# A transformer layer on eight cores: the copies of the transposed attention probabilities go from VectorE to ScalarE

## What was changed

The function v_evacs on VectorE, called between the maxima and the normalising of each slot, goes. ScalarE gets s_evacs, which does the same copies, called after the large and the small exponentials of each slot.

```diff
-            def v_evacs(gs):
-                nonlocal tg
-                h, s_ = slots[gs]
-                nP = NPH[s_]
-                for tk in range(8 * nP):
-                    v.wait_ge(tmm, tg + 1)
-                    v.tensor_copy(PT[:, tk * 512:(tk + 1) * 512],
-                                  pspt[:, (tg % 2) * 1024:
-                                       (tg % 2) * 1024 + 512]).then_inc(ptv, 1)
-                    tg += 1
...
             for gs in range(len(slots)):
                 sx_at = v_maxes(gs)
-                if gs >= 1:
-                    v_evacs(gs - 1)
                 v_finals(gs, sx_at)
                 if gs >= 1:
                     v_ctx(gs - 1)
-            v_evacs(len(slots) - 1)
             v_ctx(len(slots) - 1)
 
         @blk.scalar
         def _(s):
             pc = 0
             scoc = 0
+            tg = 0
+            slots2 = [(h, s) for h in range(NH) for s in range(4)]
+
+            def s_evacs(gs):
+                nonlocal tg
+                _, sp = slots2[gs]
+                for tk in range(8 * NPH[sp]):
+                    s.wait_ge(tmm, tg + 1)
+                    s.copy(PT[:, tk * 512:(tk + 1) * 512],
+                           pspt[:, (tg % 2) * 1024:
+                                (tg % 2) * 1024 + 512]).then_inc(ptv, 1)
+                    tg += 1
+
...
                             s.activation(STT[:, rb + 14: rb + 14 + nP],
                                          STT[:, rb + 10: rb + 10 + nP],
                                          AF.Exp).then_inc(sco, 1)
+                    if gs >= 1:
+                        s_evacs(gs - 1)
+            s_evacs(len(slots2) - 1)
```

More of the change, by code:

```diff
@@ L545, in _ @@
             scoc = 0
+            tg = 0
[9 more added lines that the diff above has]
+                    tg += 1
             for h in range(NH):
                 for s_ in range(4):
+                    gs = h * 4 + s_
                     nP = NPH[s_]
-                    pb0 = ((h * 4 + s_) % 2) * 4 * S
+                    pb0 = (gs % 2) * 4 * S
                     for r_ in range(4):
```

## What the kernel has to compute

```python
def _L0_attn_ref(x, qkv_w, qkv_b, out_w, out_b):
    b, s, h = x.shape
    qkv = x @ qkv_w + qkv_b
    q, k, v = jnp.split(qkv, 3, axis=-1)
    ...
    q, k, v = (to_heads(q), to_heads(k), to_heads(v))
    scores = jnp.einsum('bhid,bhjd->bhij', q, k) + _alibi_mask(s, NUM_HEADS)[None]
    attn = jax.nn.softmax(scores, axis=-1)
    ctx = jnp.einsum('bhij,bhjd->bhid', attn, v)
    ctx = ctx.transpose(0, 2, 1, 3).reshape(b, s, NUM_HEADS * HEAD_SIZE)
    return ctx @ out_w + out_b
...
    g = jnp.einsum('bsh,ih->bsi', hidden_state, Wg)
    u = jnp.einsum('bsh,ih->bsi', hidden_state, Wu)
    h = jax.nn.silu(g) * u
    return jnp.einsum('bsi,hi->bsh', h, Wd)
...
x = x + _layernorm(_L0_attn_ref(_layernorm(x, axis=-1), ...), axis=-1)
x = x + _layernorm(_L0_ffn_ref(_layernorm(x, axis=-1), ...), axis=-1)
```

## The kernel as it stood

| | |
|---|---|
| time, median of 4 runs | 9814.02 us (9492.76 to 10226.35) |
| the profiled execution's own time | 9499.45 us |
| its span on the profiled core | 9497.9 us |
| spans of the 8 cores | 9419.2 to 9497.9 us |
| busy: TensorE, VectorE, ScalarE | 73%, 31%, 18% of the span |
| in the stretch 2700 to 5100 us, inside attention: granted TensorE clock | 0.56 to 0.57 |
| in 3300 to 3900 us: TensorE, VectorE, ScalarE busy | 415.69, 382.93, 146.85 of 600 us |

### Its profile

How to read it: one execution, slowest core, us unless ns; L and a number is a source line. 1 busy time by engine, 2 the same in 40 slices (tenths; PEclk the granted TensorE clock), 3 DMA queues, 4 the chain that set the end, 5 groups by cost and what they waited for, 6 DMA issues and landing times. The chain is left out here.

```text
span 9497.9 us, 82063 instructions; the slowest of 8 cores (9419.2 to 9497.9 us)
## 1 busy us (share of the span) xinstructions
PE 6941.0 (73%) x29696; PEld 2786.2 (29%) x29696; DVE 2948.7 (31%) x5488; ACT 1673.9 (18%) x2574; POOL 729.1 (8%) x1231
## 2 busy tenths in 40 slices
PE   0096385567667667676776758799699969997997
PEld 0043132222222222222222223233233323342333
DVE  4200000103666666666666644110111011101111
ACT  6211010012222222222222216000100010001001
POOL 0000000000000000000000000002301320041023
PEclk9998697886555555555555569899899879998998
DMA  7912602341000000000000034554655355445544
GB/s 226 197 40 58 120 29 53 75 76 55 14 14 16 23 14 14 14 14 14 14 25 14 3 128 151 132 136 99 159 122 135 85 146 124 115 117 149 131 106 132
DMA packets 686164, 781.86 MB, mean 82 GB/s; under 512 B 234918, under 2 KB 636390, under 8 KB 658984
## 3 DMA queue, kind: packets, MB, share of 16 engines
q0 software_dynamic: 421216, 470.06, 20.3%
q1 hardware_dynamic: 264552, 306.55, 11.8%
HBM read 407.37 MB, written 117.44 MB: 55 GB/s over the span
## 5 line engine op out<-in xcount | busy, mean ns | idle before, releaser
L926 PE MATMUL d_pgu<-d_ha,d_wd 128*128 128x512 bf16 x4096 | 945.1, 396 | 23.5 <-DMA d_wd<-down_u 23.4
L887 PE MATMUL d_pgu<-d_l,d_wg 128*128 128x512 bf16 x4096 | 933.8, 382 | 0.0
L898 PE MATMUL d_pgu<-d_l,d_wu 128*128 128x512 bf16 x4096 | 928.7, 380 | 0.0
L408 PE MATMUL b_pspt<-b_id,b_pb 128*128 128x128 bf16 x5120 | 647.7, 301 | 267.7 <-DVE b_ptb L520 246.9
L1016 DVE TENSOR_SCALAR d_ua<-d_pgu,d_su 128x512 bf16<-128x512 f32 x256 | 192.2, 751 | 1786.6 <-PE d_pgu L898 1786.6
L384 PE MATMUL b_psA<-b_al,b_on 2*128 2x512 bf16 x640 | 351.5, 549 | 489.5 <-ACT b_pb L555 460.9
L233 PE MATMUL A2K_pa<-A2K_X,A2K_W 128*128 128x512 bf16 x1024 | 227.7, 384 | 566.9 <-DMA A2K_X<-ln1x_s 566.9
L233 PE MATMUL A2V_pa<-A2V_X,A2V_W 128*128 128x512 bf16 x2048 | 468.7, 392 | 225.7 <-DMA A2V_X<-ln1x_s 225.7
L520 DVE COPY b_ptb<-b_pspt 128x512 bf16<-128x512 bf16 x1280 | 536.9, 424 | 244.4 <-PE b_pspt L408 240.5
L826 POOL DMA_DIRECT2D d_wd<-down_u x1024 | 542.9, 572 | 782.5 <-PE d_pgu L926 761.3
L408 PEld LDWEIGHTS b_pspt<-b_id,b_pb 128*128 128x128 bf16 x5120 | 452.9, 128 | 478.0 <-issue 436.2
(11 more groups left out here) (149 smaller groups left out, 5395.9 us busy)
## 6 DMA issues: line engine op xcount, KB each, us to landing
d_wg<-gate_u POOLq DMA_DIRECT2D x64, 2048.0 KB, 9.6
d_wu<-up_u POOLq DMA_DIRECT2D x64, 2048.0 KB, 14.5
d_wd<-down_u POOLq DMA_DIRECT2D x1024, 128.0 KB, 2.3
a_xt<-x_seq SPq DMA_DIRECT2D x32, 1024.0 KB, 6.6
ln1x_s<-a_lnx SPq DMA_DIRECT2D x32, 512.0 KB, 7.7
a_xt<-x_own SPq DMA_DIRECT2D x16, 1024.0 KB, 7.7
A2K_Wf<-qkv_w POOLq DMA_DIRECT2D x16, 1024.0 KB, 11.7
k_s<-A2K_st SPq DMA_DIRECT2D x32, 512.0 KB, 2.6
```

The costliest lines, as they stand in the source:

```text
L408: ins = t.transpose(pspt[:, (tg % 2) * 1024 + r_ * 128: (tg % 2) * 1024 + (r_ + 1) * 128], PB[:, pb0 + r_ * S + tk * 128: pb0 + r_ * S + ( ...
L887: ins = t.matmul(psG, WG[:, (sxg % 2) * 8192 + hh * 512 + i * 128: (sxg % 2) * 8192 + hh * 512 + (i + 1) * 128], L3T[:, hh * 512:(hh + 1) ...
L898: ins = t.matmul(psU, WU[:, (sxg % 2) * 8192 + hh * 512 + i * 128: (sxg % 2) * 8192 + hh * 512 + (i + 1) * 128], L3T[:, hh * 512:(hh + 1) ...
L926: ins = t.matmul(psD[:, hm * 512:(hm + 1) * 512], WD[:, ((idg % 2) * 8 + ii) * 512 + hm * 128: ((idg % 2) * 8 + ii) * 512 + (hm + 1) * 128 ...
```

## Timing with the edit

Slower: a run takes 3.6% more time than it did.

| | before | after |
|---|---|---|
| median of all timed runs | 9814.02 us (10 runs) | 10163.64 us (7 runs) |
| lowest to highest | 9492.76 to 10226.35 | 9840.59 to 10710.49 |
| ratio of the undisturbed runs | 1 | 1.0365, 95% interval [1.0308, 1.0422] |
| attention stage, first to last context copy, median of 8 cores | 3279 us | 3656 us |

The account below looks back on a forecast made before the run. The prediction took one chain through VectorE, TensorE and ScalarE to bound the attention stage; 30 us more a head, 480 for 16, made 9,973 on the fastest run, 10,294 on the median; forecast 10,230 us, range 9,930 to 10,420.

Parts of the forecast that it names:

- The order: Four-block slot, attention stage: three quarters of the normalising, 11.3 us, stand ahead of the copies; context matmuls follow alone.
- the context matmuls: Four-block slot: 24 context matmuls on TensorE, standing alone behind the copies, at 0.41 us each.
- the copy: ScalarE copying a 128x512 tile out of PSUM: 687 ns against VectorE's 0.43 us, about 0.76 us a tile in rhythm.
- half the difference between the two copies: Copies in the attention stage: with two PSUM buffers, half of ScalarE's extra copy time shows, giving about 0.76 us a tile.
- The turn-round to the next slot: End of a four-block slot: turn-round plus the first score block of the next slot, about 2.2 us.
- The other side: Attention scores: TensorE keeps 2.4 GHz, giving 550 us back, about 9,750 us; chance within 2% 0.10, over 2% faster 0.04.
- the sum of 480 us: Attention stage: extra time of slots with one to four blocks, 30 us a head, 480 us for 16 heads.

## Review

### Why the prediction was right, and which terms were too large

The main cause of the loss is the place of the copies in ScalarE's order, behind four small exponentials that wait for VectorE's normalising (in slots of two to four blocks; a slot is 512 queries of a head against 1 to 4 blocks of keys). The attention stage, from its first context copy to its last, as the median of the 8 cores, took 3279 us before and 3656 with the change as made. With every copy left on ScalarE, but put as a whole ahead of those exponentials, where VectorE had had them, it took 3442: that place alone gives back 213 of the 376 us. With the copies in quarters, one ahead of each small exponential, it took 3228, less than before, since the copies then run beside the normalising, which before stood behind them. For the same copies on the same engine the place is worth up to 427 us, more than the whole loss.

**The order was read rightly.** The prediction said that three quarters of the normalising, 11.3 us in a four-block slot, would come to stand ahead of the copies, and the context matmuls behind them alone. In a four-block slot of the profile after, the copies began at 3386.58, 11.7 us after the last maximum ended at 3374.85; TensorE stood 13.85 us with both PSUM buffers full, and VectorE then waited 22.02 us for the context matmuls. With the copies kept on VectorE but moved behind the fourth small exponential, the stage grew by 251 us, without any slower copy.

**ScalarE's slower copy was a real cost, but not the main one.** With the copies on ScalarE at the old place, ahead of the small exponentials, the stage grew by 163 us: a pair of tiles takes 1.41 us (1.07 busy, 0.33 waiting for transposes) where VectorE's took 1.26, 0.075 us a tile, 96 us for 1,280; and the copies start later, since ScalarE must first finish the last large exponential (1.2 us in a one-block slot, 3424.11 to 3425.30), about 77 us for 64 slots. That estimate makes 173, near the 163 measured; slot by slot it fits less well (3.0 us in the four-block slot, where 2.5 were measured, and 3.6 in the one-block slot, where 4.5 were). At the new place the exchange of engines is worth about 126 us (3656 against 3530). The two parts, 251 and 163, add to 414, more than 376: each was measured with the other at its old value, and in the changed kernel the later start is hidden where the copies wait for the normalising anyway. That last reason is argued, not run.

**The size was too large in two terms.** The prediction summed 480 us; the stage grew by 376, and the whole time by 346 (the ratio 1.0365 on 9492.76). First, the copy: the prediction took 687 ns, from another ScalarE instruction that reads a 128x512 tile out of PSUM, and from it 0.76 us a tile. The copy took 586 ns and the rhythm was 0.703 us a tile; 0.057 on 1,280 tiles is 73 us of the 104 that the sum was too large. The step of the prediction by which half the difference between the two copies shows in the rhythm held: half of 161 ns is 80 ns a tile, and 75 ns were measured. The borrowed row was a scaled activation of f32 with one scale for each partition, and this copy is of bf16 and has no such scale; no run here changes the scale alone. The Trainium skill, "ScalarE: Activation LUTs", section "What ACT_TABLE_LOAD costs", says that each such pointer operand adds about 93 ns to an activation; the two rows differ by 101 ns, which is near it. It gives 186 ns + 0.833 ns an element for one without, an estimate of 613 ns here; the trace's 586 is 4% less, and the trace decides.

Second, the context matmuls: the prediction took 0.41 us each from a slot with 8 of them, 9.9 us for 24. They took 8.03, because TensorE's clock rose while they ran: it was granted at 0.50 from 3403.4 to 3407.4, with a context matmul issued every 0.43 us, and at 1.00 from 3409.4 to 3411.4, with one every 0.22. The row borrowed came from the shortest run of them, 3.29 us long, in which the mean was 0.56. The turn-round to the next slot was 1.7 us (0.33 between the last copy and the context matmuls, 1.39 from their end at 3411.46 to the next slot's first vector operation), against 2.2. So the four-block slot came to 11.7 + 16.5 + 0.3 + 8.0 + 1.4 = 37.9 us, not 41.6; measured from the end of its last maximum it was 38.0.

**The other side did not come.** The prediction named a TensorE that keeps its 2.4 GHz level through the scores as the strongest way to be no slower. The mean granted clock of the stage was 0.57 before and 0.56 after. Behind a four-block slot, the score matmuls right after the context matmuls were issued every 0.32 us, the higher level, in both kernels, and later ones every 0.53.

**The whole time.** Against the predicted 10,230 us the median came to 10163.64, inside the range 9,930 to 10,420. That is partly luck: the sum of 480 us was 104 to 134 us too large, and on the fastest time of before it makes 9,973, where the fastest measured was 9840.59, below the range. The forecast lay near the median because it was set between that sum and the one on the median of before, 9814.02, and not because each term had the right size.

### What to carry to other kernels

Work that is moved to an idle engine joins that engine's queue: ask which waits stand ahead of it there, and what used to run beside it. Here an engine busy 18% of the span was a bad place for the copies behind its waits and a good one between them, a difference of 427 us in the attention stage for the same instructions. Before borrowing a duration from another row of the same shape, compare the operands too.

### What the runs showed of the hardware that was not expected

A long burst of transposes did not raise TensorE's clock. Two stretches of after on core 0 (start and end in us, length, busy time with count of TensorE's matmuls, its weight loads, VectorE, ScalarE and GpSimd, then the granted clock, the DMA's share and GB/s): first the context matmuls of a four-block slot, below them the transposes that ran just ahead:

```profile
3402.50:3411.70 9.20, 8.27 (x25) 2.97 (x25) 0.06 (x1) 0.61 (x2) 0.00 (x0) 0.65 0.00 0
3386.50:3402.50 16.00, 11.79 (x88) 7.62 (x88) 2.24 (x8) 12.34 (x24) 0.00 (x0) 0.50 0.01 2
```

Through 16 us of transposes, TensorE busy for 11.79 of them, the clock stayed at 0.50, the 1.2 GHz level; among the context matmuls right after them it rose (0.65 as the mean of the stretch). The Trainium skill says so in "TensorE: Matmul & The Clock Gate", section "Part 4: PE-mode transpose": the faster clock does not engage for transposes. The trace agrees, in the kernel before too: 0.50 in the transposes between 3431 and 3446 us, and 0.78 in the 12 us of context matmuls and scores from 3446. It does not show the reason, since the transposes came in groups, with 0.34 us of waiting in every 1.41 of after, and no run here has them without such gaps.
